# Post-norm attention and LoRA layer on eight cores: Strassen-type phases regrouped by column half, with the sum T1 kept in the weight ring

## The edit

The order of the phases becomes P1, P2 (both halves each), then P5, P6, P3 for half 0, P5, P6, P3 for half 1, then P7 and P4 (both halves each). The tile with T1 is not stored and not loaded again: the buffer stays taken for four more pairs, and the block that makes T2 out of T1 is added onto it in place, once T1 has been split. Ring buffers go to whichever was used longest ago. P5, P6 and P3 now stand in two separate groups each, so their pieces of x are split twice; the number of groups of a matrix goes from 7 to 10. The sums of x that P6 and P3 need are made one phase earlier or in closer order, as are the additions of residual and bias and the reloads of x.

```diff
-STORED = (P5, P6)
-BASE = {P1: (0, 0), P2: (1, 0), P5: (0, 0), P6: "t1", P3: (1, 1), P7: (0, 1), P4: "t2"}
+STORED = (P6,)
+PHASES = [(P1, 0), (P1, 1), (P2, 0), (P2, 1), (P5, 0), (P6, 0), (P3, 0), (P5, 1), (P6, 1),
+          (P3, 1), (P7, 0), (P7, 1), (P4, 0), (P4, 1)]
+GROUPS = [P1, P2, P5, P6, P3, P5, P6, P3, P7, P4]
+GROUP_OF = [0, 0, 1, 1, 2, 3, 4, 5, 6, 7, 8, 8, 9, 9]
+BASE = {P1: (0, 0), P2: (1, 0), P5: (0, 0), P3: (1, 1), P7: (0, 1)}
...
+        if prod(w // 4) == P6:
+            k = slot_of[w - 4]
+        else:
+            k = last_use.index(min(last_use))
+            before_load[w] = last_use[k]
+            loads[k] += 1
+        slot_of[w] = k
+        load_no[w] = loads[k]
+        last_use[k] = w + 4 if prod(w // 4) == P5 else w
...
-        for x in range(5 * 28):
+    for x in range(5 * 40):
...
-            t = (x // 4) * 8 - 4 + p + (2 if late else 1)
+            t = first_pair[x] - 4 + (2 if late else 1)
+            if p == 3 and g in (3, 4, 5, 6, 7):
+                t -= 1
...
             def add_raw(w):
-                pool.wait_ge(S[f"raw{k}"], 16 * (w // NRAW + 1))
+                if prod(f) == P6:
+                    pool.wait_ge(S["w_lo"], w - 4 + 1)
+                else:
+                    pool.wait_ge(S[f"raw{k}"], 16 * load_no[w])
                 pool.dma_start(out=raw(w), in_=d_w[m][i, j, q, s],
                                accum_op=ALU.add).then_inc(S[f"add{k}"], 16)
...
+                if m in (MQ, MK) and (ph, s) == (8, 0):
+                    load_x21(m + 1)
                 if m in (MQ, MK) and (ph, s) == (9, 2):
-                    load_x21(m + 1)
-                if m in (MQ, MK) and (ph, s) == (10, 2):
                     load_x12(m + 1)
-                if m in (MQ, MK) and (ph, s) == (12, 0):
+                if m in (MQ, MK) and (ph, s) == (11, 0):
                     for p in range(4):
                         load_x11(m + 1, p)
...
-                        if (ph, s) == (7 + q, 1):
+                        if (ph, s) == (6 + 3 * q, 0):
                             sum_x12(q)
```

More of the change, by code:

```diff
@@ L68, in build_nc @@
     d_out = nc.dram_tensor("out", [NTOK, D], F32, kind="ExternalOutput").ap()
-    d_t1 = [nc.dram_tensor(f"t1_{m}", [2, 4, 128, 1024], F32, kind="Internal").ap()
-            for m in range(5)]
     d_t2 = [nc.dram_tensor(f"t2_{m}", [2, 4, 128, 1024], F32, kind="Internal").ap()
@@ L78, in prod, with half @@
     def prod(f):
-        return (f % NPH) // 2
+        return PHASES[f % NPH][0]
+    def half(f):
+        return PHASES[f % NPH][1]
     def has_eye(w):
@@ L84, in has_eye, with group, x_of @@
         return (f >= MF * NPH and prod(f) in (P1, P5, P6, P3, P7)
[L85 to L90, removed]
+                and s // 2 == half(f))
+    eyes, slot_of, load_no, acc_no, store_no, before_load = [], {}, {}, {}, {}, {}
+    loads, adds, stores = [0] * NRAW, [0] * NRAW, [0] * NRAW
+    last_use = [-NRAW + k for k in range(NRAW)]
     for w in range(NPAIR):
         eyes.append((eyes[-1] if w else 0) + (1 if has_eye(w) else 0))
+        if prod(w // 4) == P6:
[7 more added lines that the diff above has]
+        last_use[k] = w + 4 if prod(w // 4) == P5 else w
         if prod(w // 4) in ADDED:
-            per_slot[w % NRAW] += 1
-            acc_no[w] = per_slot[w % NRAW]
+            adds[k] += 1
+            acc_no[w] = adds[k]
         if prod(w // 4) in STORED:
-            stores[w % NRAW] += 1
-            store_no[w] = stores[w % NRAW]
+            stores[k] += 1
+            store_no[w] = stores[k]
     def evicted_dve(f):
         return (f // NPH) * 12 + max(0, f % NPH - 1)
-    def s_first(x):
-        return (x // 4) * 8 + x % 4
-    s_at = {}
-    for x in range(5 * 28):
-        m, pi, p = x // 28, (x // 4) % 7, x % 4
+    def group(f):
+        return (f // NPH) * 10 + GROUP_OF[f % NPH]
+    def x_of(t):
+        return group(t // 4) * 4 + t % 4
+    first_pair, last_pair = {}, {}
+    for t in range(NPAIR):
+        first_pair.setdefault(x_of(t), t)
+        last_pair[x_of(t)] = t
+    s_at, sum_at = {}, {}
+    for x in range(5 * 40):
+        m, g, p = x // 40, (x // 4) % 10, x % 4
         if x < 4:
@@ L114, in build_nc @@
         else:
-            late = (pi == P1 and m >= MO) or (pi == P5 and m >= MO)
-            t = (x // 4) * 8 - 4 + p + (2 if late else 1)
+            late = g in (0, 2) and m >= MO
+            t = first_pair[x] - 4 + (2 if late else 1)
+            if p == 3 and g in (3, 4, 5, 6, 7):
+                t -= 1
         s_at.setdefault(t, []).append(x)
-    sum_at = {}
     for m in range(5):
[L121 to L128, removed]
+        base = m * NPH * 4
+        for p in range(4):
+            for pi, t in ((P5, 12 + p + (2 if m >= MO else 1)),
+                          (P6, 16 + (0, 1, 2, 2)[p]), (P3, 20 + (0, 1, 2, 2)[p]),
+                          (P7, 32 + (1, 2, 3, 3)[p])):
+                sum_at.setdefault(base + t, []).append((m, pi, p))
     v_loads = [sum(c % 8 % 5 == b % 8 % 5 for c in range(b + 1)) for b in range(16)]
@@ L214, in raw @@
         def raw(w):
-            k = w % NRAW
+            k = slot_of[w]
             return WR[:, k * 1024:(k + 1) * 1024]
@@ L233, in s_source @@
         def s_source(x):
-            pi, p = (x // 4) % 7, x % 4
+            pi, p = GROUPS[(x // 4) % 10], x % 4
             return {P1: xq(0, 0, p), P2: xq(0, 1, p), P5: xq(1, 0, p), P6: xq(0, 0, p),
@@ L240, in piece @@
         def piece(m, ph):
-            if m > MV or ph // 2 not in (P2, P3, P7, P4):
+            if m > MV or prod(ph) not in (P2, P3, P7, P4):
                 return None
@@ L244, in piece @@
             return {P2: (z[2], 0, 0), P3: (z[3], 0, 1),
-                    P7: (z[1], 1, 1), P4: (z[0], 1, 0)}[ph // 2]
+                    P7: (z[1], 1, 1), P4: (z[0], 1, 0)}[prod(ph)]
         pieces_of = {}
@@ L251, in build_nc @@
                 if piece(m, ph):
-                    key = (piece(m, ph)[0], ph % 2)
+                    key = (piece(m, ph)[0], half(ph))
                     pieces_of.setdefault(key, [0]).append(
@@ L265, in load_raws @@
                 f, s = w // 4, w % 4
[L266 to L275, removed]
+                m, q, pi = f // NPH, half(f), prod(f)
+                k, before_w = slot_of[w], before_load[w]
+                if before_w >= 0:
+                    sync.wait_ge(S["w_lo"], before_w + 1)
+                    if before_w in store_no:
+                        sync.wait_ge(S[f"tst{k}"], 16 * store_no[before_w])
+                if pi == P4:
+                    ws = (m * NPH + PHASES.index((P6, q))) * 4 + s
+                    sync.wait_ge(S[f"tst{slot_of[ws]}"], 16 * store_no[ws])
+                    src = d_t2[m][q, s]
                 else:
@@ L287, in _ @@
             for w in range(1, NPAIR):
-                load_raws(w)
+                if w in before_load:
+                    load_raws(w)
             for tb in range(4):
@@ L302, in store_sum @@
                 f, s = w // 4, w % 4
-                dst = (d_t1 if prod(f) == P5 else d_t2)[f // NPH][f % 2, s]
-                pool.wait_ge(S[f"add{w % NRAW}"], 16 * acc_no[w])
+                k = slot_of[w]
+                pool.wait_ge(S[f"add{k}"], 16 * acc_no[w])
                 if has_eye(w):
                     pool.wait_ge(S["eye"], eyes[w])
-                pool.dma_start(out=dst, in_=raw(w)).then_inc(S[f"tst{w % NRAW}"], 16)
+                pool.dma_start(out=d_t2[f // NPH][half(f), s],
+                               in_=raw(w)).then_inc(S[f"tst{k}"], 16)
             def add_raw(w):
                 f, s = w // 4, w % 4
-                m, q, (i, j) = f // NPH, f % 2, ADDED[prod(w // 4)]
-                k = w % NRAW
-                pool.wait_ge(S[f"raw{k}"], 16 * (w // NRAW + 1))
+                m, q, (i, j) = f // NPH, half(f), ADDED[prod(f)]
+                k = slot_of[w]
+                if prod(f) == P6:
+                    pool.wait_ge(S["w_lo"], w - 4 + 1)
+                else:
+                    pool.wait_ge(S[f"raw{k}"], 16 * load_no[w])
                 pool.dma_start(out=raw(w), in_=d_w[m][i, j, q, s],
@@ L318, in store_piece @@
                 z, i, l = piece(m, ph)
-                q = ph % 2
+                q = half(ph)
                 pool.wait_ge(S["ev_dve"], evicted_dve(m * NPH + ph))
@@ L363, in sum_x12 @@
                 pool.wait_ge(S[f"x12_ld_{q}"], 16)
-                pool.wait_ge(S["ev_dve"], evicted_dve(MO * NPH + 6 + q))
+                pool.wait_ge(S["ev_first"], 1 + q)
                 for c in range(2):
@@ L379, in add_x22, with add_bias @@
                                accum_op=ALU.add).then_inc(S[f"x22_add_{q}"], 16)
-            def add_bias(name, k, l, ph, q):
-                pool.wait_ge(S["ev_dve"], evicted_dve(MF * NPH + ph + q))
+            def add_bias(name, k, l, q):
+                if k == 1:
+                    pool.wait_ge(S["ev_first"], 3 + q)
+                else:
```

(61 more changed lines are left out.)

26 lines of the change are left out of this document (13 added, 13 removed), and 4 rows, old and new, of the table STATS_AT.

## The computation

```python
x = L0_attn_x                                    # (1, 8192, 2048), float32
q, k, v = ((x @ W.T).reshape(B, S, 16, 128) for W in (Wq, Wk, Wv))
scores = jnp.einsum('bshd,bsgd->bshg', q, k) / math.sqrt(128)
attn = jax.nn.softmax(scores, axis=-1)
out = jnp.einsum('bshg,bsgd->bshd', attn, v).reshape(B, S, E)
x = layernorm(x + out @ Wo.T)
result = x @ base_w.T + base_b
gate = ...          # softmax of x @ router_w.T + router_b, top 2 of 8, normalised
mid = jnp.einsum('nd,edr->ner', xf, lora_A) * gate[:, :, None]
x = layernorm(x + result + 2.0 * jnp.einsum('ner,erd->nd', mid, lora_B))
```

## The kernel as it stood

| | before |
|---|---|
| time, median of 3 runs | 1763.91 us (1722.32 to 1809.61) |
| the profiled execution: its time | 1720.31 us |
| the profiled execution: span of its slowest core | 1718.7 us |
| spans of the 8 cores | 1707.5 to 1718.7 us |
| TensorE matmul busy | 1666.4 us, 97% of the span |
| VectorE busy | 892.3 us, 52% |
| ScalarE busy | 540.9 us, 31% |
| moved by DMA | 373.36 MB, 217 GB/s (read 294.28, written 75.50 MB) |

### Its profile

One profiled execution on the slowest core, in us unless ns is written; L12 is line 12 of the kernel. 1 busy time (PEld: TensorE's weight loads), 2 busy tenths in 40 slices (PEclk: granted clock), 3 DMA queues, 4 the chain that ended last, 5 costly groups with the idle time before them and its releaser, 6 DMA issues.

```text
span 1718.7 us, 22714 instructions; the slowest of 8 cores (1707.5 to 1718.7 us)
## 1 busy us (share of the span) xinstructions
PE 1666.4 (97%) x8468; PEld 1368.5 (80%) x8468; DVE 892.3 (52%) x888; ACT 540.9 (31%) x589; POOL 245.7 (14%) x328
## 2 busy tenths in 40 slices
PE   9999998899999989999997999999999999989997
PEld 6888887688888768778886888888888887877775
DVE  3365544335555445685653332556765435366565
ACT  3332222232222214432233436322233242222222
POOL 0022021102211120022011000221110001220110
PEclk9999999999999999999999999999999999999999
DMA  9699699637987998899489555899994236995783
GB/s 291 200 256 289 170 254 251 188 111 220 259 256 199 271 251 282 267 297 289 154 221 271 149 160 165 233 284 282 248 231 132 74 89 188 268 265 161 188 224 100
DMA packets 112571, 373.36 MB, mean 217 GB/s; under 512 B 10672, under 2 KB 27072, under 8 KB 109648
## 3 DMA queue, kind: packets, MB, share of 16 engines
q0 software_dynamic: 47856, 193.63, 46.2%
q1 hardware_dynamic: 41552, 148.92, 26.1%
q10 hardware_dynamic: 23056, 29.36, 5.4%
HBM read 294.28 MB, written 75.50 MB: 215 GB/s over the span
## 4 chain that ended last, share of the span: by engine, by line
PE 79%; DMA 9%; issue 7%; DVE 2%; POOL 2%; ACT 1%; DVEq 0%; ACTq 0%; POOLq 0%; SPq 0%
PE PS L471 74%; DMA WR<-bw 5%; PE PS L494 2%; DMA WR<-wq 1%; PE PS L552 1%; DMA XR<-v_rows 1%; PE PS L524 1%; PE PS L508 1%; DMA XR<-xq 1%; POOL WR L314 1%; DMA WR<-wk 0%; PE PS L483 0%; DVE WH L934 0%; ACT WH L665 0%; POOL XR L340 0%
## 5 line engine op out<-in xcount | busy, mean ns | idle before, releaser
L471 PE MATMUL PS<-WH,SR 128*128 128x512 f32 x4032 | 940.0, 393 | 9.1 <-DVE WH L934 5.0
L471 PEld LDWEIGHTS PS<-WH,SR 128*128 128x128 f32 x4032 | 756.1, 189 | 171.7 <-issue 16.0
L934 DVE TENSOR_TENSOR WH<-WR,WH 128x1024 fp32r<-128x1024 f32 x279 | 341.6, 1224 | 744.9 <-ACT WH L665 744.8
L471 PE MATMUL PS<-SR,WH 128*128 128x512 f32 x2664 | 615.3, 393 | 21.7 <-DVE WH L934 20.7
L471 PEld LDWEIGHTS PS<-SR,WH 128*128 128x128 f32 x2664 | 506.0, 190 | 130.9 <-issue 24.8
L665 ACT CAST WH<-WR 128x1024 fp32r<-128x1024 f32 x279 | 292.6, 1049 | 964.5 <-PE PS L471 743.7
L1010 DVE TENSOR_TENSOR SR<-XR,SR 128x1024 fp32r<-128x1024 f32 x139 | 169.7, 1221 | 29.7 <-ACT SR L690 29.6
L690 ACT CAST SR<-XR 128x1024 fp32r<-128x1024 f32 x139 | 145.7, 1048 | 74.7 <-DVE XR L995 69.6
L947 DVE TENSOR_TENSOR AC<-AC,PS 128x2048 f32<-128x2048 f32 x69 | 155.7, 2281 | 0.0
L307 POOL DMA_DIRECT2D t<-WR x80 | 47.9, 599 | 307.6 <-DVE WR L929 60.1
L314 POOL DMA_DIRECT2D WR<-bw x32 | 27.9, 870 | 202.4 <-DMA WR<-bw 172.9
(11 more groups left out here) (120 smaller groups left out, 523.9 us busy)
## 6 DMA issues: line engine op xcount, KB each, us to landing
t<-WR POOLq DMA_DIRECT2D x80, 512.0 KB, 7.0
WR<-t SPq DMA_DIRECT2D x80, 512.0 KB, 8.0
WR<-wk SPq DMA_DIRECT2D x40, 512.0 KB, 4.9
WR<-wv SPq DMA_DIRECT2D x40, 512.0 KB, 6.6
WR<-wo SPq DMA_DIRECT2D x40, 512.0 KB, 6.5
WR<-bw SPq DMA_DIRECT2D x40, 512.0 KB, 4.1
WR<-wq SPq DMA_DIRECT2D x39, 512.0 KB, 7.9
WR<-wq POOLq DMA_DIRECT2D x32, 512.0 KB, 9.3
```

The lines of the kernel that those rows point to most:

```text
L471: inst = pe.matmul(out, stat, mov, start=(first and c == 0 and n == 0), stop=(last and c == 1 and n == 2))
L934: dve.tensor_sub(wslot(w, 1).bitcast(F32R), raw(w), wslot(w, 0).bitcast(F32R)).then_inc(S["w_lo"], 1)
```

## Expected

The prediction took TensorE to bound the kernel, with only its gaps to be won: 1720 - 7 (MF) - 10 (ends of MQ and MK) + 5 (crowding) = 1708 us, likeliest 1712 us, range 1685 to 1755.

## Timing with the edit

Change in run time: -1.6%.

The new kernel takes 1693.79 us (median of 4 runs, 1692.52 to 1696.23); the ratio to the kernel before is 0.9835, 95% interval 0.9811 to 0.9859, so some 28 us less. The ratio compares fast executions alone (in slow ones the cores of one die show a lower granted clock), and of the four executions of the kernel before that stand beside the new one's, those are the ones of 1722.32 and 1722.67 us and not those of 1763.91 and 1809.61. A second comparison on another chip gave 0.979 (0.967 to 0.991). The forecast was 1712 us within 1685 to 1755.

A forecast was written before the change was run, and what follows sets the result against it.

The forecast's parts named there:

- That TensorE bounds the kernel, and only its gaps can be won: Whole kernel: TensorE makes 108 matmuls per quiet 24 us, number unchanged; stalls estimated at 45 to 50 us in all.
- T1 and MF, forecast 7 us: In MF, removing T1's stores and reloads should close most of the gap from waits running through weight loads: 7 us.
- The ends of MQ and MK, forecast 10 us: Ends of MQ and MK: less traffic and earlier x reloads close a third to a half of the gaps, 10 us together.
- VectorE's extra splits, forecast 73 us nearly all hidden: On VectorE, 60 added low splits of x, 1.221 us each, 73 us; nearly all hidden, as VectorE is busy 52%.
- some 5 us lost by crowding: In MO and MF, sums, splits and evictions crowding into phases 4 to 9 may lose some 5 us.
- The sum and the allowance: Whole kernel: the terms sum to 1708 us; likeliest time put at 1712 us, as earlier measured times exceed the profiled one.
- The strongest rival: VectorE, in order, waits for an eviction or residual sum, weight's low part late: 40 us more, 1760 us; slower by over 2%: 0.11.

## Afterwards

### Why the prediction held, and which step was too small

The main cause of the 28 us: GpSimd's queue no longer falls behind TensorE at the ends of MQ and MK, the products that make q and k. (A product has 14 phases of four weight tiles; an addition is a transfer on GpSimd's queue that adds a second block onto a weight tile, and it shares the queue with the reloads of x and the stores of finished pieces.) That is worth 23 of the 27 us by which the profiled executions differ (mean of the eight cores). Phases 11 to 13 of the two matrices took 80.7 and 76.8 us before and 67.5 and 66.8 now. MF, the last product, gives 7 us, and MV and MO take back 3. It takes two parts of the change together: x reloaded earlier, and something in the new order of phases.

- **That TensorE bounds the kernel, and only its gaps can be won: right.** A quiet phase is 21.76 us in both kernels. TensorE's waits for split weights on core 0 fell from 25.7 to 8.3 us, and the mean granted clock rose from 0.986 to 0.993. 0.014 x 1718.7 = 24 us of lost clock became 0.007 x 1692.2 = 12 us, so by core 0's rows 12 us came back in clock beside 17 in waiting.
- **T1 and MF, forecast 7 us: right in size; the cause is narrowed, not settled.** MF is 7.1 us shorter. In the old order with T1 neither stored nor loaded, MF was 7.8 us shorter, and the stretch from 1533 us had 106 matmuls instead of 76; with the reloads of x put back late in the new kernel MF kept its 362.4 us. So it comes with T1 out of the way and not with the reloads. But the first of these kernels also left out 40 additions onto tiles, and both it and the new kernel lost the wait for T1's way through HBM together with its bytes; what the bytes alone are worth was not run.
- **The ends of MQ and MK, forecast 10 us: the step that was too small.** I counted "about a third to a half of the gaps there"; it was 23 of 27 us. The two parts of the change were weighed as if each took its share, but they count only together. With the reloads early alone, the old order took 75.3 and 75.0 us at the two ends, 5.4 and 1.8 less than before (the second within the scatter between executions): the gap went from phase 13 of MQ (31.0 us) to phase 12 (31.8). With the new order and late reloads, the ends took 78.3 and 77.6 us, which is the kernel before within the scatter of 3 us; by its ratio, 0.9917, this kernel still kept 14 us, of which MF is 7 and the rest stands in no phase of its one profiled execution. With T1 left out alone, they took 81.7 and 78.9, so nothing was won. With both, the gaps are nearly gone. The rows show how a gap opens: the addition for a tile comes later than TensorE wants the tile. In the kernel before that addition was issued at 311.59 us, 16.7 after the one ahead of it, and ScalarE waited 9.85 us for the tile; in the new one TensorE waits 2.8 us at the matching place, one phase earlier. In the old order with early reloads the addition of that earlier place was issued 2.2 us later than in the new kernel, TensorE waited 4.8 us, and phase 12 of MQ took 29.5 us on that core instead of 26.5 (mean of the eight cores: 31.8 instead of 24.0, and 26.5 in a second execution of the new kernel).
- **What in the new order does its part stays open.** T1's traffic alone is not it: leaving it out of the old order left the ends at 81.7 and 78.9 us. One member is found: the result of the product P3 for half 0 is stored two phases earlier, and putting that store back (with late reloads) lengthened phase 11 of MQ from 22.3 to 26.4 us and of MK from 22.3 to 24.5. Whether this store is also what keeps the gap from moving to phase 12 when the reloads are early, or the freed T1 traffic ahead of it, or the other use of the ring of weight buffers, no run separates: the old order with early reloads and without T1 was not run. One run speaks against the traffic: the new kernel with 80 copies of T1's size in phases 4 to 8 kept its ends at 69.0 and 70.3 us, without a gap, but on a chip with a lower clock, where gaps were smaller in some kernels.
- **VectorE's extra splits, forecast 73 us nearly all hidden, with some 5 us lost by crowding: right, except for the place.** The splits took 240.5 - 169.7 = 70.8 us more. Phases 4 and 5 lost 2.4 us in MV and 2.2 in MO, and phase 4 0.25 us in each of MQ and MK: 5 us, of which 3 are left over the whole of MV and MO. It was MV and MO, not MO and MF: MF took 362.4 us, within 1 us of the 361.7 that it took in the old order without T1. That the crowding of VectorE is what these phases lost to was not tested.
- **The sum and the allowance.** 1720 - 7 - 10 + 5 = 1708 was 14 us over the measured 1694, which is the 13 us missing at the ends of MQ and MK. The 4 us added for the spread of the times before pointed the wrong way. The range 1685 to 1755 held the time.
- **The strongest rival, an in-order VectorE late in each dense phase (1760 us): did not happen.** VectorE was busy 20.16 of 24 us in the stretch of MO from 1191 us, and TensorE still made 108 matmuls in it at a clock of 1.00; phases 4 and 5 of MQ, MK, MV and MO together lost the 5 us above.

The Trainium skill, page "DMA: Bandwidth & Descriptors", section "SWDGE vs HWDGE vs iDMA", says that a transfer which accumulates can only be issued from GpSimd, and that for the transfers GpSimd issues only one queue is allocated. The trace agrees as far as it shows: every addition onto a tile, 32 per matrix, stands on GpSimd's queue, in one order with the x reloads and the stores. By that rule the additions can't be moved off the crowded queue, while plain reloads and stores could; that was not tried here.

The Trainium skill, page "TensorE: Matmul & The Clock Gate", Part 1, says that the clock has only two levels, 1.2 and 2.4 GHz. The trace agrees as far as it shows: a matmul of 128x512 takes 389 ns in the median and up to 799 in the kernel before, about twice as long. By that rule a stretch at 0.72, as at the end of MQ with the reloads late, is a mixture of the two levels.

### What to carry to other kernels

Where one in-order queue carries both urgent transfers (additions onto the next tiles) and large ones that can wait (reloads, stores), the place of each large one counts as well as the bytes: with the same transfers, only three reloads put back later, the new kernel lost half of its gain (ratio 0.9917 instead of 0.9835). Look at how far the queue is ahead of the engine at every stage. Moving one may only move the gap: the reloads alone shifted a 10 us gap by one phase and left a ratio of 0.9948, whose interval reaches 1.0004; the new order with late reloads gave 0.9917; both together gave 0.9835. So don't add up shares of a gap; ask for each addition when it is issued and when it is wanted.

### What the runs showed that I had not expected

- A short wait costs more than itself. On core 0 the new kernel waited 2.8 us for a split weight in phase 12 of MQ and the phase took 26.5 us, 4.7 over a quiet one; the old order with early reloads waited 4.8 us and took 29.5, 7.7 over, with the clock at 0.90 in the stretch after instead of 0.94. In a second execution of the new kernel, core 6 waited 6.5 us and took 31.2, 9.4 over.
- GpSimd stands idle far longer ahead of the store of a q piece than it takes to issue it: the instruction is 0.79 us, but ahead of each of the stores quoted above GpSimd idles 5.8 to 7.9 us, and two of them stand between two additions. With no reload of x close ahead, at 216.84 us in the kernel before, it idles 3.0 us. What it waits for, the rows don't show.
- On a chip with a lower clock the gap closed in one kernel and stood in another: in the new order with late reloads phase 13 of MK took 23.3 us there and 32.2 on a chip at full clock, in the old order without T1 30.6 and 31.2. A gap of this kind can't be judged on a slower engine.
